# Order of the output products inside the attention groups, and one pass over eight PSUM banks for the last chunk

### What is the reference?

```python
# layer 1, per sequence of 2048 tokens, 32 heads of 32 (values: 64 a head)
xn = _layernorm(x)
q = einsum('bsm,hmd->bshd', xn, W_Q) + b_Q      # rotary afterwards, same for k
scores = q @ k^T / SCALE, causal, 16 virtual keys
z = softmax(scores) @ v                          # (tokens, 2048)
attn = z @ W_O                                   # (2048, 1024): "z" groups
h = gelu(xn @ ternary(W1).T + b1)                # (tokens, 4096)
ffn = h @ ternary(W2).T + b2                     # (4096, 1024): "h" groups
x = x + attn + ffn
```

### What was edited?

Three things. First, inside a group tile 1 follows one piece behind tile 0, each tile in its own bank with its own semaphore, so that its four products of a piece come in a row; each tile is copied out as soon as it ends, and the next group's tile waits for the copy of its own bank alone. Second, the z groups come before the h groups in chunks 2 and 3, and chunk 1 has no fill in its first pair of heads. Third, the last chunk's groups are gone: one pass over eight banks (four tiles of 128 tokens by two halves of the columns) takes 8 pieces of the projection's weights, with z read straight from SBUF (it isn't spilled any more for this chunk), and then 16 pieces of W2 and h, each loaded once. A piece here holds two steps of the contraction for both halves and serves 16 products. Eight bias products end the tiles, ScalarE and VectorE copy four each, and eight accumulating stores follow.

```diff
+    stg2 = at("stg2", (128, 4, 512), F32, base0 + 8 * KB)
...
-    fill_groups = [[], groups_of("h", 0), groups_of("h", 1) + groups_of("z", 0),
-                   groups_of("h", 2) + groups_of("z", 1) + groups_of("z", 2)]
-    tail_groups = groups_of("h", 3) + groups_of("z", 3)
-    all_groups = [g_ for l_ in fill_groups for g_ in l_] + tail_groups
+    fill_groups = [[], groups_of("h", 0), groups_of("z", 0) + groups_of("h", 1),
+                   groups_of("z", 1) + groups_of("z", 2) + groups_of("h", 2)]
+    all_groups = [g_ for l_ in fill_groups for g_ in l_]
     group_no = {g_: n_ for n_, g_ in enumerate(all_groups)}
 
-    def products_in(kind):
-        return 66 if kind == "h" else 32
-
-
-    fill_at = [(n_, r_) for n_, g_ in enumerate(all_groups) for r_ in range(products_in(g_[0]))]
-    fill_first = []
-    for c_ in range(4):
-        fill_first.append(sum(products_in(g_[0]) for l_ in fill_groups[:c_] for g_ in l_))
-    fill_first.append(sum(products_in(g_[0]) for l_ in fill_groups for g_ in l_))
+    def pieces_in(n):
+        return 8 if all_groups[n][0] == "h" else 4
+
+
+    fill_at, fill_first = [], []
+    for l_ in fill_groups:
+        fill_first.append(len(fill_at))
+        for g_ in l_:
+            n_ = group_no[g_]
+            k_ = pieces_in(n_)
+            for q_ in range(k_ + 2):
+                if q_ < k_:
+                    fill_at += [(n_, 0, -1)] * (q_ == 0 and g_[0] == "h")
+                    fill_at += [(n_, 0, 4 * q_ + f_) for f_ in range(4)]
+                if 1 <= q_ <= k_:
+                    fill_at += [(n_, 1, -1)] * (q_ == 1 and g_[0] == "h")
+                    fill_at += [(n_, 1, 4 * q_ - 4 + f_) for f_ in range(4)]
+    fill_first.append(len(fill_at))
...
+        skip = 1 if c == 1 else 0
         head = 6 if c >= 1 else 0
         wts = [160 + 512 - lo_of(c, k) for k in range(steps_of[c])]
-        rest = tot_c - 16 * head
+        rest = tot_c - (16 - skip) * head
 
         def upto(hp2, j2):
+            hp2 -= skip
+            if hp2 < 0:
+                return fill_first[c]
             n = head * (hp2 + (1 if j2 >= 1 else 0))
-            return fill_first[c] + n + rest * (hp2 * sum(wts) + sum(wts[:j2])) // (16 * sum(wts))
+            return fill_first[c] + n + rest * (hp2 * sum(wts) + sum(wts[:j2])) // ((16 - skip) * sum(wts))
...
-    def groups_ended(rng):
-        return [fill_at[m][0] for m in rng if fill_at[m][1] == products_in(all_groups[fill_at[m][0]][0]) - 1]
+    def tiles_ended(rng):
+        return [fill_at[m][0:2] for m in rng if fill_at[m][2] == 4 * pieces_in(fill_at[m][0]) - 1]
...
-    stream += [("g", n_, q_) for g_ in tail_groups for n_ in (group_no[g_],)
-               for q_ in range(8 if g_[0] == "h" else 4)]
+    stream += [("zt", 0, q_) for q_ in range(8)] + [("ht", 0, q_) for q_ in range(16)]
...
+            if p[0] == "zt":
+                e.dma_start(out=wst[:, sl, 0:2048].rearrange("p (h v) -> p h v", h=2),
+                            in_=wo_sc.rearrange("p (h v) -> p h v", h=2)[:, :, p[2] * 1024:p[2] * 1024 + 1024]
+                            ).then_inc(s_pc[sl], 16)
+                return
+            if p[0] == "ht":
+                f = 2 * p[2]
+                e.dma_start(out=wst[:, sl, 0:2048].rearrange("p (h v) -> p h v", h=2),
+                            in_=w2t_sc.rearrange("p (h v) -> p h v", h=2)[:, :, f * 512:f * 512 + 1024]
+                            ).then_inc(s_pc[sl], 16)
+                if f == 0:
+                    for b in range(3):
+                        e.wait_ge(s_hd[b], 16 * h_stores(b, 4))
+                e.dma_start(out=wst[:, sl, 2048:3072].rearrange("p (q f t) -> p q f t", q=2, f=2),
+                            in_=hsp[3, :, :, f:f + 2, :].rearrange("q p f t -> p q f t")
...
-            e.wait_ge(s_zn, 16 * (c + 1))
-            e.dma_start(out=zsp[c].rearrange("q p v t -> p q v t"), in_=zT[:]).then_inc(s_zd, 16)
-        for n in range(len(all_groups) - len(tail_groups), len(all_groups)):
-            result(n)
...
+        for t in range(4):
+            r0 = 1536 + t * 128
+            e.wait_ge(s_te, t + 1)
+            e.dma_start(out=o_out[r0:r0 + 128, 0:512], in_=stg2[:, t, :], accum_op=OP.add).then_inc(s_ta, 16)
+            e.wait_ge(s_fe, 2 * len(all_groups) + t + 1)
+            e.dma_start(out=o_out[r0:r0 + 128, 512:1024], in_=stg[:, t, :], accum_op=OP.add
+                        ).then_inc(s_oa[t], 16)
...
-        def result(n, src):
-            e.wait_ge(s_fp, n + 1)
-            for t in range(2):
-                m = 2 * n + t
-                if m >= 4:
-                    e.wait_ge(s_oa[m % 4], 16 * (m // 4))
-                e.tensor_copy(stg[:, m % 4, :], src[:, t * 512:t * 512 + 512]).then_inc(s_fe, 1)
+        def result(n, t):
+            m = 2 * n + t
+            e.wait_ge(s_fp[t], n + 1)
+            if m >= 4:
+                e.wait_ge(s_oa[m % 4], 16 * (m // 4))
+            e.tensor_copy(stg[:, m % 4, :], pp[3][:, t * 512:t * 512 + 512]).then_inc(s_fe, 1)
...
-        tail_first = len(all_groups) - len(tail_groups)
         def fill(m):
-            n, r = fill_at[m]
-            kind = all_groups[n][0]
-            hf = all_groups[n][3]
-            t = n - tail_first
-            ps = pp[3] if t < 0 else pp[(3, 0, 1)[t % 3]]
-            if r == 0:
+            n, t, f = fill_at[m]
+            kind, hf = all_groups[n][0], all_groups[n][3]
+            ps = pp[3][:, t * 512:t * 512 + 512]
+            if f == (-1 if kind == "h" else 0):
                 if n == 0:
                     e.wait_ge(s_b2r, 16)
                     e.wait_ge(s_ev, 16)
-                elif t <= 0:
-                    e.wait_ge(s_fe, 2 * n)
-                elif t >= 3:
-                    e.wait_ge(s_fe, 2 * (n - 2))
-                if t == 1:
-                    e.wait_ge(s_fh, 128)
-            if kind == "h":
-                if r < 2:
-                    e.matmul(ps[:, r * 512:r * 512 + 512], lhsT=CBc("ones")[0:1, :],
-                             rhs=b2r[0:1, hf * 512:hf * 512 + 512], start=True, stop=False)
-                    return
-                r -= 2
-            nk = 32 if kind == "h" else 16
-            f, t2 = r // 2, r % 2
-            q = f // 4
-            i = piece_no["g", n, q]
-            if f % 4 == 0 and t2 == 0:
+                else:
+                    e.wait_ge(s_fe, 2 * n - 1 + t)
+            if f < 0:
+                e.matmul(ps, lhsT=CBc("ones")[0:1, :], rhs=b2r[0:1, hf * 512:hf * 512 + 512],
+                         start=True, stop=False)
+                return
+            i = piece_no["g", n, f // 4]
+            if f % 4 == 0 and t == 0:
                 e.wait_ge(s_pc[i % NS], landed[i])
-            c0 = 2048 + (f % 4) * 256 + t2 * 128
-            ins = e.matmul(ps[:, t2 * 512:t2 * 512 + 512], lhsT=wst[:, i % NS, c0:c0 + 128],
+            c0 = 2048 + (f % 4) * 256 + t * 128
+            last = f == 4 * pieces_in(n) - 1
+            ins = e.matmul(ps, lhsT=wst[:, i % NS, c0:c0 + 128],
                            rhs=wst[:, i % NS, (f % 4) * 512:(f % 4) * 512 + 512],
-                           start=(kind == "z" and f == 0), stop=(f == nk - 1))
-            if f == nk - 1 and t2 == 1:
-                ins.then_inc(s_fp, 1)
-            elif f % 4 == 3 and t2 == 1:
+                           start=(kind == "z" and f == 0), stop=last)
+            if last:
+                ins.then_inc(s_fp[t], 1)
+            elif f % 4 == 3 and t == 1:
                 ins.then_inc(s_pu, 1)
+        def last_chunk():
+            e.wait_ge(s_fe, 2 * len(all_groups))
+            e.wait_ge(s_zn, 64)
+            for q in range(24):
+                kind, k0 = ("zt", q) if q < 8 else ("ht", q - 8)
+                i = piece_no[kind, 0, k0]
+                e.wait_ge(s_pc[i % NS], landed[i])
+                for f in range(2):
+                    for t in range(4):
+                        for hf in range(2):
+                            if kind == "zt":
+                                st = zT[:, t // 2, 2 * k0 + f, (t % 2) * 128:(t % 2) * 128 + 128]
+                            else:
+                                c0 = 2048 + (t // 2) * 512 + f * 256 + (t % 2) * 128
+                                st = wst[:, i % NS, c0:c0 + 128]
+                            b = (6, 7, 0, 1, 2, 3, 4, 5)[2 * t + hf]
+                            if q == 0 and f == 0 and t == 1 and hf == 0:
+                                e.wait_ge(s_fh, 128)
+                            w0 = hf * 1024 + f * 512
+                            ins = e.matmul(bank[b], lhsT=st, rhs=wst[:, i % NS, w0:w0 + 512],
+                                           start=(q == 0 and f == 0), stop=False)
+                ins.then_inc(s_pu, 1)
+            for t in range(4):
+                for hf in range(2):
+                    e.matmul(bank[(6, 7, 0, 1, 2, 3, 4, 5)[2 * t + hf]], lhsT=CBc("ones")[0:1, :],
```

(64 more changed lines are left out.)

### What does the profiler show before the change?

One profiled execution on the slowest core, in us unless ns is written; L12 is line 12 of the kernel. 1 busy time (PEld: TensorE's weight loads), 2 busy tenths in 40 slices (PEclk: granted clock), 3 DMA queues, 4 the chain that ended last, 5 costly groups with the idle time before them and its releaser, 6 DMA issues.

```text
span 3000.5 us, 47324 instructions; the slowest of 8 cores (2971.7 to 3000.5 us)
## 1 busy us (share of the span) xinstructions
PE 2345.2 (78%) x16756; PEld 1285.2 (43%) x16756; DVE 966.5 (32%) x1844; ACT 1148.0 (38%) x1932; POOL 429.4 (14%) x570
## 2 busy tenths in 40 slices
PE   4078888889887852998645879989999899888765
PEld 2077777878787721443211323333333323223222
DVE  5302212665000064766555523312223111112100
ACT  3032232232232102850033247637675567665200
POOL 0212221112121111000022311110111000111101
PEclk9589999999999855999855889989999999889998
DMA  9869999998989947998642765665566655556698
GB/s 249 177 109 167 164 173 167 170 177 157 181 158 174 204 159 197 271 307 186 184 149 90 254 215 153 169 206 153 144 158 181 206 138 148 138 147 159 199 275 211
DMA packets 166449, 541.78 MB, mean 181 GB/s; under 512 B 39616, under 2 KB 43840, under 8 KB 155088
## 3 DMA queue, kind: packets, MB, share of 16 engines
q0 software_dynamic: 61344, 228.30, 41.2%
q1 hardware_dynamic: 104160, 308.32, 33.6%
q10 hardware_dynamic: 720, 2.13, 0.2%
HBM read 1125.95 MB, written 101.71 MB: 409 GB/s over the span
## 4 chain that ended last, share of the span: by engine, by line
PE 52%; DMA 28%; DVE 7%; issue 5%; ACT 4%; DVEq 2%; POOL 1%; another core or an unknown queue 1%; SPq 0%; ACTq 0%; POOLq 0%
DMA ring<-L_W,ov_i 10%; PE p L1465 10%; PE p L1428 8%; PE p L801 8%; PE p L812 6%; PE p L1406 6%; PE p L1510 5%; DMA wbuf<-L_W 5%; DMA wst<-hsp 4%; PE p L1117 3%; DMA ring<-L_W 3%; ACT expT L1529 3%; DMA wst<-zsp 1%; PE p L1135 1%; DMA xs<-xslot 1%
## 5 line engine op out<-in xcount | busy, mean ns | idle before, releaser
L1529 ACT ACTIVATE expT<-p,shcol 128x1024 bf16<-128x1024 f32 (+5 forms) x704 | 641.9, 929 | 380.0 <-PE p L1406 364.1
L1465 PE MATMUL p<-wst 128*128 128x512 bf16 x1536 | 476.6, 409 | 133.7 <-DMA wst<-hsp 84.1
L1428 PE MATMUL p<-expT,v_ext 128*65 128x512 bf16 (+5 forms) x1408 | 389.1, 360 | 85.9 <-DVE expT L1549 79.3
L801 PE MATMUL p<-xTs,ring 128*128 128x128 bf16 x6144 | 381.1, 226 | 64.7 <-DMA ring<-L_W,ov_i 48.0
L812 PE MATMUL p<-ring,hT 128*128 128x256 bf16 x3072 | 364.5, 280 | 53.2 <-DMA ring<-L_W,ov_i 36.5
L801 PEld LDWEIGHTS p<-xTs,ring 128*128 128x128 bf16 x6144 | 371.7, 102 | 75.3 <-issue 71.6
L812 PEld LDWEIGHTS p<-ring,hT 128*128 128x128 bf16 x3072 | 305.2, 100 | 105.3 <-issue 60.3
L1549 DVE TENSOR_TENSOR expT<-expT,cb 128x256 bf16<-128x256 bf16 (+3 forms) x320 | 83.3, 264 | 717.2 <-ACT expT L1529 716.9
L1465 PEld LDWEIGHTS p<-wst 128*128 128x128 bf16 x1536 | 125.5, 101 | 351.8 <-issue 291.4
L1406 PE MATMUL p<-qrot,krot 32*128 32x512 bf16 (+5 forms) x1408 | 254.8, 359 | 16.2 <-SPq L320 12.5
L896 ACT ACTIVATE hT<-p,b1x 128x128 bf16<-128x128 f32 x512 | 146.4, 368 | 265.6 <-PE p L801 265.6
(11 more groups left out here) (213 smaller groups left out, 1805.0 us busy)
## 6 DMA issues: line engine op xcount, KB each, us to landing
ring<-L_W POOLq DMA_DIRECT2D x64, 2048.0 KB, 18.7
wst<-w2t_sc SPq DMA_DIRECT2D x128, 512.0 KB, 4.4
wring<-L_W SPq DMA_DIRECT2D x64, 512.0 KB, 11.5
wst<-w1t_sc SPq DMA_DIRECT2D x64, 512.0 KB, 4.4
wst<-hsp SPq DMA_DIRECT2D x128, 256.0 KB, 5.2
wst<-wo_sc SPq DMA_DIRECT2D x64, 512.0 KB, 4.0
wbuf<-L_W SPq DMA_DIRECT2D x32, 512.0 KB, 4.7
wbuf<-L_W POOLq DMA_DIRECT2D x32, 512.0 KB, 4.8
```

The lines of the kernel that those rows point to most:

```text
L801: ins = e.matmul(bank[n % 2][:, f * 128:f * 128 + 128], lhsT=ring[:, sl, c0:c0 + 128], rhs=xTs[:, j, a, :], start=(a == 0), stop=(a == 7))
L1428: ins = e.matmul(ps[0:65, k * 512 + lo:k * 512 + 512], lhsT=v_ext[0:rows, j, 2 * hp + k, :], rhs=expT[0:rows, n % 3, k, lo:512], start=(j ...
L1465: ins = e.matmul(ps[:, t2 * 512:t2 * 512 + 512], lhsT=wst[:, i % NS, c0:c0 + 128], rhs=wst[:, i % NS, (f % 4) * 512:(f % 4) * 512 + 512], ...
L1529: e.activation(expT[0:rows, n % 3, :, lo:512], pp[n % 2][0:rows, :].rearrange("p (k q) -> p k q", k=2)[:, :, lo:512], ACT.Exp, bias=eps_sh ...
```

### How fast was the old version?

| what | value |
|---|---|
| median of three runs | 3019.66 us (2999.77, 3019.66, 3153.81) |
| profiled execution, its own time | 3002.31 us |
| its span on the slowest core (core 6) | 3000.5 us |
| spans of the eight cores | 2971.7 to 3000.5 us |
| 1738 to 2821 us (chunks 1 to 3): TensorE busy, ScalarE busy | 968.11, 659.65 us |
| same stretch: granted clock, DMA share | 0.94, 0.60 |
| 2821 to 3000.5 us (last groups): TensorE busy | 104.27 us |
| same stretch: granted clock, DMA share, DMA rate | 0.86, 0.91, 247 GB/s |

### Faster or slower?

Change in run time: -6.2%.

The changed kernel takes 2824.1 us (median of four runs, 2817.99 to 2956.46), the kernel before 3012.21 us beside it. The ratio is 0.9377, with a 95% interval of 0.9333 to 0.9422: faster by 188 us, where 115 us had been forecast. The profiled execution spans 2816.4 us on its slowest core (core 5), against 3000.5 us before. One of the four runs lay in a slower state that both kernels show now and then; comparisons leave it out.

What follows compares the result with a forecast made beforehand. TensorE was taken as the bound from chunk 1 on, loads as setting the end's pace. Gains of 32 + 38 + 65 = 135 us, less 20 discounted, take 115 us off 3002: about 2888 us, range 2848 to 2940.

Steps and rivals of the forecast that it cites:

- The last stretch: End after attention: 8 x 512 KB and 16 x 768 KB loads, TensorE sets the pace, 114 us instead of 179.5, 65 saved.
- Shorter packets: In the last pass, loads go in shorter packets, which may cost a few of the 65 us saved there.
- The waits at the starts of chunks: Three starts of a chunk's fill wait 39.6 us for freshly spilled h; the new order takes back 32.
- The waits for copies: Copies of the two-bank result hold TensorE for 48.2 us; the distance between tiles should free 38.
- The clock: A denser TensorE may get less clock (0.94 beside attention); part of a 20 us discount, against a few us regained.
- The taking over: Masks, exponentials and the ring take over some freed TensorE waits; part of the 20 us discount.
- minus 20: Discount of 20 us on the summed gains, for less clock and waits taken over by other work.
- The way to the slower side: Clock falls to half for the whole last pass, below 0.9 beside attention; ends near 3070 us; slower given 0.02.

### Why was the prediction right in direction and too small?

The kernel went from 3012.2 to 2824.1 us, 188 us less, where 115 us less had been forecast. The profiled executions differ by 184.1 us in span. The measured gain has two causes. The larger one: the groups beside attention no longer stall TensorE at their ends and starts, which took away their waits and, with them, the lowered clock behind each wait; chunks 1 to 3 became 106.3 us shorter (72.8 us less idle time of TensorE and 33.5 us less busy time for the same products), of those 184.1 us. The other: the last chunk's products, which had waited for 38 MB of loads, are paced by TensorE now, and their stretch became 70.6 us shorter. With the new last pass alone the kernel took 2917.6 us beside 2995.4 us for the kernel before; the rest came with the first cause.

- **The last stretch: right.** The prediction counted loads of 17 MB instead of 38 MB, concluded that TensorE and not the loads would set the pace, and gave 114 us for the stretch instead of 179.5. It took 108.9 us. The products ran at 0.216 us each, at a granted clock of 1.00, 82.6 us for 382 of them, where 0.90 had been allowed; from the last product to the end it took 23 us, where 19 had been given. Shorter packets, which might have cost a few us, cost nothing that shows: TensorE waited for no load in this pass, and a 512 KB load landed in 4.5 us instead of 9.3.
- **The waits at the starts of chunks: right.** Of 39.6 us for freshly spilled h, 32 were to go; 6.7 us were left. With the old order of groups put back alone, waits for h of 13 to 17 us stood at the three starts again and the kernel took 2846.4 us, 0.952 of the kernel before, against 0.9377 for the change whole.
- **The waits for copies: the size a little low, and in part by luck.** The lag between a group's two tiles was to hide each copy and free 38 of 48.2 us; all of it went. But with the tiles in turn again and the new order of groups kept, only 12.6 us of these waits came back: the order, meant for another wait, removes most of them by itself, which the prediction did not see.
- **The clock: the step that failed, with the wrong sign.** The prediction took 20 us off the sum: a denser TensorE might be granted less clock, and masks, exponentials and loads would take some of the freed waits over, against "a few" us regained because products no longer start slowly behind long waits. The taking over came true, and was small: of the 81.1 us of waits for h and copies that went, 8.3 us came back as other idle time of TensorE. The clock did the opposite of what was feared. In chunks 2 and 3 the same products kept TensorE busy 36.8 us less, because the granted clock rose from 0.95 and 0.90 to 1.00, the upper of its two levels (2.4 GHz) throughout, while TensorE was more densely busy: 98% of chunk 3 (329.9 of 338.1 us) instead of 88%. In chunk 1 the busy time rose by 3.3 us. So where minus 20 stood, the traces have 36.8 - 3.3 - 8.3 = plus 25 us. That is 45 us, most of the 69 us between the 115 us forecast and the 184.1 us of the spans; the rest is 10 us more of waits for copies, 6 us more in the last stretch, 1 us more at the starts, and 7 us in stretches where both kernels do the same, which no step of the prediction covers. The rows to see it in stood in the trace of before: the first products behind a wait of 13.36 us took 5.91 us for 16 where eight took 1.89 us, and behind waits of only 3 us a pair of products took 1.06 us instead of 0.59.
- **The way to the slower side did not occur.** The clock was to fall to half for the whole last pass and below 0.9 beside attention, which would have ended near 3070 us. In the dense last pass it stayed at 1.00 on all eight cores at once (2710 to 2770 us, TensorE busy for 59.7 to 60 of the 60 us).

Why the waits had been long was understood only by experiment. At each group's end two PSUM tiles are copied by VectorE, in 1.3 us. In the old order of groups all eleven inner ends of chunk 3 fell 0.5 to 4 products behind the start of a pair of heads. There VectorE first collects and casts the last pair's values, 1.22 and 0.85 us, and the wait became about 3 us. The products behind it then ran at the lower clock (a granted clock of 0.50 for 4.7 us behind one wait of 2.80 us, 1.00 before the wait and again 6 us after it). Moving the products of chunk 3 by five against the attention, with nothing else changed, switches this off and on: in the kernel that had only the new last pass, it took the waits for copies from 31.8 to 5.8 us, the clock from 0.90 to 0.97 and chunk 3 from 411.8 to 361.9 us; in the kernel with the new order of groups and the tiles in turn, the move the other way took the waits from 4.7 to 31.0 us, the clock from 0.99 to 0.91 and chunk 3 from 344.6 to 397.3 us.

So the change holds two cures for one illness. The lag of one tile behind the other hides a copy wherever a group ends. The order with projections first, meant for the freshly spilled h, also happens to shift every group's end in chunk 3 in front of a pair's start. Without the lag the kernel took 2825.2 us (0.9456 of the kernel before, 0.941 to 0.9502) against 2824.1 us (0.9377, 0.9333 to 0.9422) with it. These are different chips and intervals that overlap: the medians differ by 1 us, the ratios by 0.8%, so what the lag adds to the new order is not settled; the traces give it 15 us in chunks 2 and 3 (265.4 + 344.6 against 256.5 + 338.1). With the old order of groups, the same lag is worth about 70 us: 2846.4 us against 2917.6 us on one chip.

What stays open: how much of chunk 2's 31.9 us is due to ends moved and how much to its start, since the move was made in chunk 3 alone.

### What carries over to other kernels?

When small groups are dealt out along a longer loop, work out where each group's end falls within the loop's step and what the engine that must empty its banks has queued there; nearly equal periods (32 products against 32.5) put every end in the same place, good or bad. A short stall of TensorE costs its own length and the slow products behind it: read the durations of the products after the wait, and credit both when the wait is to go. Where each load serves eight products and the DMA share is above 0.9, let it serve 16 by using all eight banks: here that alone was worth 2.5% (1.7 to 3.3%).

### What did the runs show of the hardware?

- Short stalls cost clock: chunk 3 stood at 0.90 to 0.91 with eleven waits averaging 2.8 to 3.0 us, and at 0.99 with ten waits of at most 1.2 us. Between chunk 3 before and after, TensorE's busy time differs by 28.1 us, with eleven such waits and one of 10.4 us before and none after: about 2.3 us of slow products for each of the twelve, an estimate that shares them out evenly.
- Dense work did not lower it. All eight cores ran chunk 3 of the changed kernel at a granted clock of 0.99 to 1.00 with TensorE busy for 96 to 98% of the time. The Trainium skill, "TensorE: Matmul & The Clock Gate", Part 1, describes a clock that is low by default and released by activity. The rise from 0.90 to 1.00 with the denser stream agrees.
- Eight accumulating stores of 256 KB issued together landed in 9.2 us at the median, as 16 spread ones did before (9.5 us). Nothing was moved any more after 2808 us, 15 us behind the last product; the execution ended 8 us after that.
